# Earlier waits for the gathers of tiles 2 and 3 in a fused embedding lookup, interaction and MLP kernel

**Trace summary.** How to read it: one execution, slowest core, us unless ns; L and a number is a source line. 1 busy time by engine, 2 the same in 40 slices (tenths; PEclk the granted TensorE clock), 3 DMA queues, 4 the chain that set the end, 5 groups by cost and what they waited for, 6 DMA issues and landing times.

```text
span 102.5 us, 2517 instructions
## 1 busy us (share of the span) xinstructions
PE 96.5 (94%) x980; PEld 81.9 (80%) x980; DVE 73.0 (71%) x161; ACT 61.3 (60%) x146; POOL 61.8 (60%) x69
## 2 busy tenths in 40 slices
PE   5999999999999999999999999969999899998982
PEld 2338886888888888788879999969999798997971
DVE  3089999999999999999962899950714904198120
ACT  5076638698967975893245999812752923196220
POOL 5777777777687777777877777777777700000000
PEclk9999999999999999999999999999999999999999
DMA  1799788998898789998211222211212100000000
GB/s 43 192 342 400 213 304 190 334 322 242 193 316 243 209 301 129 401 368 274 64 50 53 56 53 58 53 53 51 58 51 56 53 26 0 10 0 0 6 0 1
DMA packets 6636, 14.78 MB, mean 144 GB/s; under 512 B 1824, under 2 KB 2336, under 8 KB 6624
## 3 DMA queue, kind: packets, MB, share of 16 engines
q1 hardware_dynamic: 4704, 10.68, 33.7%
q0 software_dynamic: 1920, 3.94, 13.1%
HBM read 14.61 MB, written 0.00 MB: 142 GB/s over the span
## 4 chain that ended last, share of the span: by engine, by line
PE 71%; DVE 15%; DMA 4%; ACT 4%; issue 4%; SPq 0%; DVEq 0%
PE gram_ps L561 14%; PE gram_ps L529 11%; PE gram_ps L524 9%; PE mlp_ps L590 8%; PE turn_ps L542 6%; PE mlp_ps L524 6%; PE mlp_ps L529 6%; DVE hot L484 5%; DVE z_sb L268 4%; DMA ids_bc<-in_ids_t_dram 4%; PE mlp_ps L630 4%; DVE lower_sb L489 3%; PE mlp_ps L566 3%; PE mlp_ps L638 2%; ACT z_sb L268 2%
## 5 line engine op out<-in xcount | busy, mean ns | idle before, releaser
L386 POOL DMA_INDIRECT emb<-in_tbl_dram,ids_sb x60 | 60.3, 1006 | 19.3 <-issue 16.5
L484 DVE TENSOR_SCALAR hot<-ids_bc,row_f 125x1024 fp32r<-125x1024 int32 x43 | 30.3, 764 | 0.0
L268 DVE COPY z_sb<-gram_ps 32x128 f32<-32x128 f32 (+1 forms) x64 | 17.0, 266 | 11.4 <-PE gram_ps L561 7.6
L268 ACT COPY z_sb<-gram_ps 32x128 f32<-32x128 f32 (+1 forms) x64 | 15.7, 245 | 7.9 <-PE gram_ps L561 6.2
L561 PE MATMUL gram_ps<-embT 128*64 128x56 f32 x512 | 16.3, 223 | 0.5 <-ACT embT L255 0.2
L561 PEld LDWEIGHTS gram_ps<-embT 128*64 128x64 f32 x512 | 15.5, 138 | 1.4 <-issue 0.8
L524 PE MATMUL gram_ps<-hot,upper_sb 125*128 125x512 f32 x64 | 16.6, 401 | 0.0
L529 PE MATMUL gram_ps<-hot,lower_sb 125*128 125x512 f32 x64 | 16.0, 392 | 0.2 <-DVE lower_sb L489 0.2
L529 PEld LDWEIGHTS gram_ps<-hot,lower_sb 125*128 125x128 f32 x64 | 11.9, 188 | 3.1 <-DVE lower_sb L489 0.6
L413 ACT CAST upper_sb<-tbl_sb 125x512 fp32r<-125x512 f32 (+1 forms) x22 | 12.9, 638 | 2.2 <-PE gram_ps L529 1.0
L489 DVE TENSOR_TENSOR lower_sb<-tbl_sb,upper_sb 125x1024 fp32r<-125x1024 f32 (+2 forms) x13 | 13.7, 1065 | 0.0
(11 more groups left out here) (50 smaller groups left out, 77.1 us busy)
## 6 DMA issues: line engine op xcount, KB each, us to landing
tbl_sb<-in_hot_tables_dram SPq DMA_DIRECT2D x9, 512.0 KB, 5.8
ids_bc<-in_ids_t_dram SPq DMA_DIRECT2D x11, 256.0 KB, 4.9
emb<-in_tbl_dram,ids_sb POOLq DMA_INDIRECT x60, 4.8
w1p_sb<-in_w_pairs_dram SPq DMA_DIRECT2D x1, 768.0 KB, 8.3
tbl_sb<-in_hot_tables_dram SPq DMA_DIRECT2D x1, 640.0 KB, 7.2
tbl_sb<-in_hot_tables_dram SPq DMA_DIRECT2D x2, 256.0 KB, 4.6
w_sb<-in_W_top_dram SPq DMA_DIRECT2D x1, 512.0 KB, 10.5
bot_sb<-in_bottom_t_dram SPq DMA_DIRECT2D x1, 256.0 KB, 6.5
```

The lines of the kernel that those rows point to most:

```text
L268: last = copy(dst.rearrange("p w b (k q) -> p w b k q", k=2), own)
L386: pool.indirect_dma_start(emb[:, t % 2, s, :], None, tbls[f], bass.IndirectOffsetOnAxis(ids_sb[:, t, f:f + 1], 0))\
L484: nc.vector.tensor_scalar(hot[0:OP, b, r:r + 2, :], ids_bc[0:OP, a, :, :], rows[0:OP, r:r + 1], None, ALU.is_equal).then_inc(hot_ready, 2)
```

**Timings so far.**

- median of 3 runs: 104.49 us (104.36 to 104.75)
- profiled execution, its own time: 104.34 us
- span in its trace: 102.5 us
- TensorE matmul busy: 96.5 us (94%)
- VectorE busy: 73.0 us (71%)
- ScalarE busy: 61.3 us (60%)
- GpSimd busy: 61.8 us (60%)
- chain that ended last, by engine: TensorE 71%, VectorE 15%, DMA 4%, ScalarE 4%, issue 4%
- granted TensorE clock over the run: 0.998

**Reference program.**

```python
e = jnp.stack([tbl_0[ids[:, 0]], ..., tbl_25[ids[:, 25]]], axis=1)      # 512 x 26 x 128
all_emb = jnp.concatenate([r_bottom_output[:, None, :], e], axis=1)     # 512 x 27 x 128
gram = jnp.einsum('bfd,bgd->bfg', all_emb, all_emb)
z = gram[:, *np.triu_indices(27, k=1)]                                  # 351 pairs
h = jnp.concatenate([z, r_bottom_output], axis=1)                       # 479
h = jnp.maximum(h @ W_top1 + b_top1, 0.0)                               # 512
h = jnp.maximum(h @ W_top2 + b_top2, 0.0)                               # 256
y = h @ W_top3                                                          # 1
```

**Modification.** The waits in `PACE` for half grams and layer parts move two to four gathers ahead, and one wait, for the sixth half gram, is added. The lookups' own waits (`"hot"`, gathers 7 to 37) stay. No work is added or removed.

```diff
 PACE = {4 + 3 * n: ("hot", n) for n in range(1, NO + 1)}
-PACE.update({42: ("gram", 1), 43: ("gram", 2), 45: ("gram", 3), 47: ("gram", 4), 49: ("l1", 1), 51: ("l1", 2),
-             53: ("l2", 1), 54: ("gram", 5), 56: ("l1", 3), 58: ("l1", 4)})
+PACE.update({38: ("gram", 1), 39: ("gram", 2), 41: ("gram", 3), 43: ("gram", 4), 46: ("l1", 1), 48: ("l1", 2),
+             50: ("l2", 1), 51: ("gram", 5), 53: ("l1", 3), 55: ("l1", 4), 57: ("gram", 6)})
```

**Predicted.** TensorE was taken to set the end from 53 to 67 us; delays of about 1.75 and 1.0 us summed to 2.75 us, giving 107.2 us, range 105.9 to 109.0 (slower 0.87).

**After the run.** New time over old: 1.0232, so slower.

The kernel with the waits moved takes 106.96 us at the median of 10 runs (106.48 to 108.35), against 104.55 us for the kernel before in 10 runs: a ratio of 1.0232 (95% interval 1.0205 to 1.0259), or 2.4 us slower. The longest of the ten ran at a lower granted clock (0.984, the others 0.997 to 1.0) and is not in the ratio. The prediction gave 107.2 us.

A forecast was written before the change was run, and what follows sets the result against it.

The forecast's parts named there:

- The old waits were free, the new ones bind: 53 to 67 us: old waits asked for things long done; moved ones hold gathers, 40 starting at 59.65 instead of 56.85 us.
- The landing time: Gathers 40 and 43: data lands 2.6 us after the gather starts, at 62.25 and 67.7 us.
- The alternative: Same gathers: landing counts from the end of the 0.94 us instruction, each stall growing by that, 4.6 us in all.
- The two stalls: TensorE waits about 1.75 us at the transposes of gathers 38 to 40, about 1.0 us more at those of 43.
- A step held up there is paid in full: TensorE, 53 to 67 us: steps follow almost without a gap, so the whole 2.75 us of delay reaches the end.
- The later waits cost nothing: After gather 43: both chains run shifted alike, gathers staying 0.3 us or more ahead of their transposes.
- The one way to the other side: Pauses speed gram copies and landings below 2.6 us; stalls shrink to nothing, time stays 104.4 us; chance of same 0.08.

**Why the prediction was right.**

**The main cause.** The change makes the kernel 2.4 us slower because TensorE, which works through its steps in order, twice waits for the data of a gather that GpSimd was made to hold (gathers are numbered in the order in which GpSimd issues them): 1.49 us of idle ahead of the transposes of gathers 38 to 40, and 0.92 us ahead of those of gathers 41 to 43. With the waits for the first two half grams alone in their early places the kernel lost 1.3 us (1.25%); with the wait for the fourth half gram alone, 0.64 us (0.61%); with the seven early waits of tile 3 (gathers 46 to 57) alone, nothing (ratio 1.0005, 0.9989 to 1.0020).

**The old waits were free, the new ones bind: right.** Before, GpSimd issued a gather every 1.25 us with 0.30 us of idle between, and every wait that the change moves asked for work that had long been done. After, gather 39 starts at 58.59 us, 0.26 us after the half gram that it waits for, and 40 at 59.84 us instead of 56.85 us. The forecast had 58.4 and 59.65 us in a run that came to this stretch 0.2 us earlier. Gather 38 was forecast 0.4 us behind its half gram and started 0.77 us behind it (56.49 us); that cost nothing, since gather 39 waits for a later half gram anyway.

**The landing time: right, and it carried the sum.** The forecast took 2.6 us, counted from the start of the instruction; the two landings on the chain took 2.47 and 2.58 us. The alternative, counting from the end of the 0.94 us instruction, would have given 4.6 us in all and is refuted. The 2.6 us was the median of the stretch in which the change acts; over the whole kernel before, the median landing is 4.8 us (2.5 to 7.8 us), which would have misled.

**The two stalls: right in place, nearly right in size.** Forecast were delays of 1.75 us and 1.0 us; counted from the start of the first half gram in each trace (53.43 us before, 53.64 us after), the steps behind the stalls come 1.71 and then another 1.14 us later, 2.85 us together against the forecast 2.75 us.

**"A step held up there is paid in full": not quite.** Of the 2.85 us, 0.35 us is given back ahead of layer 2 of tile 0, and the forecast had nothing for that. This is why its sum of 2.75 us is 0.3 us above the measured 2.4 us although its stalls were 0.1 us too small. The chain before showed 0.84 us of issue there; after, it is 0.49 us. Timeline of VectorE in the kernel before, up to the relu (L307) that layer 2 waits for:

```profile
67.08 0.59 DVE L255 COPY embT<-turn_ps 128x384 f32<-128x384 f32 x1
67.58 0.58 DVE L307 TENSOR_SCALAR h_sb<-mlp_ps,small_sb 128x128 f32<-128x128 f32 x2
```

The same in the kernel after:

```profile
68.39 0.61 DVE L255 COPY embT<-turn_ps 128x384 f32<-128x384 f32 x1
70.25 0.61 DVE L307 TENSOR_SCALAR h_sb<-mlp_ps,small_sb 128x128 f32<-128x128 f32 x2 [1.25 <-PE mlp_ps L590]
```

Before, VectorE was behind: the half of layer 1 that it takes, the second, was done at 67.08 us, and the relu began 0.50 us later, straight after a copy. After, VectorE has caught up during TensorE's stalls and sits idle for 1.25 us, so the relu follows the matmuls, done at 70.14 us, within 0.11 us. The same 0.49 us appears in the runs with only one of the two stalls, so the first 0.35 us of any delay there is free, once.

**The later waits cost nothing: right, but the margin was wrong, and luck hid it.** The forecast had the later gathers land 0.3 us or more ahead of their transposes. One did not: gather 53 was held by its new wait (0.51 us of idle ahead of it in place of 0.30 us), gather 55, two behind it, took 3.49 us to land, and the transposes of these gathers had 0.20 us of idle ahead of them. That was hidden: the wait of 0.47 us for ScalarE that stood right behind it before is gone, and layer 3's matmuls there start 2.70 us later than before, no more than layer 2's 2.71 us. Timeline of TensorE in the kernel before, layer 3 of tile 1:

```profile
82.12 0.61 PE L638 MATMUL mlp_ps<-small_sb,h_sb 128*128 128x1 f32 x4 [0.47 <-ACT h_sb L306]
```

The same in the kernel after, with the transposes ahead of it:

```profile
84.01 0.55 PE L542 MATMUL turn_ps<-ident,emb 128*128 128x128 f32 x3 [0.20 <-DMA emb<-in_tbl_dram,ids_sb]
...
84.82 0.61 PE L638 MATMUL mlp_ps<-small_sb,h_sb 128*128 128x1 f32 x4
```

**Nothing was won by the pauses.** The one way to the other side was that copies run faster while the gathers pause. The copies of the half grams out of PSUM by ScalarE and VectorE, in the kernel before (count: nanoseconds min/median/max, first and last start):

```profile
L268 ACT COPY z_sb<-gram_ps x64: 230/246/261, 55.5 to 93.1; 32x128 f32<-32x128 f32 x32, 32x96 f32<-32x96 f32 x32
L268 DVE COPY z_sb<-gram_ps x64: 248/266/284, 55.6 to 93.4; 32x128 f32<-32x128 f32 x32, 32x96 f32<-32x96 f32 x32
```

The same in the kernel after:

```profile
L268 ACT COPY z_sb<-gram_ps x64: 230/246/262, 55.8 to 95.8; 32x128 f32<-32x128 f32 x32, 32x96 f32<-32x96 f32 x32
L268 DVE COPY z_sb<-gram_ps x64: 248/267/285, 55.8 to 96.1; 32x128 f32<-32x128 f32 x32, 32x96 f32<-32x96 f32 x32
```

The medians are the same to a nanosecond, and VectorE's eight copies of the first half gram, which begin while gather 38 is held, took 2.23 us in both kernels. The two landings that TensorE waited for came at most 0.13 us sooner than the 2.6 us. TensorE's granted clock was 1.0, the upper of its two levels, in every stretch from 55 to 70 us, on either side of the stalls.

**What to carry to other kernels.**

A producer's wait on its consumer is free only while producer start, spacing and landing together fit into what the consumer still has to do; here 0.26 us to react, 1.25 us for the gather between and 2.47 us to land had to fit between the second half gram's end and the transposes of gather 40, and only a half gram and one batch of transposes, about 2.5 us, stood there. Compute that loop for each moved wait, from the rows: only the waits whose loop doesn't fit cost, and the same edit was free for seven of the waits (for one of them only because TensorE had another wait right behind) and cost 2.4 us through the others. The landing time has to come from the stretch in question: here it was 2.6 us at the median there and 4.8 us over the whole kernel. Then ask what else was late at that place, since a stall lets the other engines catch up and gives some of it back.

**What the runs showed of the hardware that was not expected.**

- A stall of TensorE costs more than the idle time that the trace shows. Behind 1.49 and 0.92 us of idle in the kernel after, 1.56 us with the first two waits alone, 0.80 us with the fourth alone, and 0.68 and 0.83 us with all but the second, the next step came 1.71, 1.14, 1.78, 1.01, 0.90 and 1.06 us late: 0.21 to 0.23 us more each time. The rows of matmuls show where it goes. Unbroken, the seven transposes take 0.99 us; split by the first stall they take 0.66 and 0.55 us, with their overlap lost. Behind the second stall the three transposes take 0.55 us in place of 0.49 us, and they no longer begin 0.16 us ahead of the end of the matmuls in front of them.
- A gather released by a wait did not always start equally soon. After the step that it waited for, gathers 39 and 43 (in the kernel after) and 46, 50 and 51 (with tile 3's waits alone) started 0.26 to 0.28 us later; gathers 38 and 53, which stand first in their batch and so have a second wait, long fulfilled, ahead of them, started about 0.77 us later, and so did 41, first in its batch too, in the run without the wait for half gram 2. The trace names the transposes as releaser for these, though no wait asks for those. Whether the second wait is the cause of the 0.5 us was not tested.
- Landing is not constant. In the kernel after it was 2.5 us at the median from 53 to 70 us and 3.8 us at most, 3.49 us for gather 55, and over the whole kernel 4.2 us at the median and up to 7.7 us. What slows single gathers stays open.
